# First layer norm: from two VectorE operations to two ScalarE activations with a bias made by VectorE

**Profile.** One profiled execution on the slowest core, in us unless ns is written; L12 is line 12 of the kernel. 1 busy time (PEld: TensorE's weight loads), 2 busy tenths in 40 slices (PEclk: granted clock), 3 DMA queues, 4 the chain that ended last, 5 costly groups with the idle time before them and its releaser, 6 DMA issues. The chain is left out here.

```text
span 3107.2 us, 53975 instructions
## 1 busy us (share of the span) xinstructions
PE 3002.0 (97%) x18808; PEld 2590.1 (83%) x18808; DVE 2212.1 (71%) x4136; ACT 1726.2 (56%) x3515; POOL 301.6 (10%) x260
## 2 busy tenths in 40 slices
PE   5999999999999999999669999999999999999999
PEld 5888888888888888888448988988988988988988
DVE  5999999999999999999685545545545545545544
ACT  4888888788787888888533323323323323323323
POOL 0111111111111111111100000000000000000000
PEclk9999999999999999999789999999999999999999
DMA  3122122212212212211510110110110110111110
GB/s 111 55 89 96 60 84 95 81 62 95 95 55 89 95 56 87 95 67 70 183 65 31 52 54 30 51 52 29 54 54 27 54 46 35 54 43 38 54 40 15
DMA packets 64336, 201.90 MB, mean 65 GB/s; under 512 B 9536, under 2 KB 10944, under 8 KB 54992
## 3 DMA queue, kind: packets, MB, share of 16 engines
q1 hardware_dynamic: 64224, 200.74, 18.0%
HBM read 149.86 MB, written 50.86 MB: 65 GB/s over the span
## 5 line engine op out<-in xcount | busy, mean ns | idle before, releaser
L1388 PE MATMUL q<-x2T_hi,fc 128*128 128x256 f32 x2048 | 519.2, 287 | 1.6 <-DVE zl L1550 1.0
L1389 PE MATMUL q<-x2T_lo,fc 128*128 128x256 f32 x2048 | 507.8, 281 | 0.0
L1400 PE MATMUL q<-proj,r_hi 128*128 128x512 f32 x1024 | 407.1, 398 | 0.0
L1400 PE MATMUL q<-proj,r_lo 128*128 128x512 f32 x1024 | 404.9, 395 | 0.0
L843 DVE SCALAR_TENSOR_TENSOR acc<-raw,cw,acc 128x256 f32<-128x256 f32 x960 | 392.7, 476 | 9.3 <-ACT acc L648 9.3
L1388 PEld LDWEIGHTS q<-x2T_hi,fc 128*128 128x128 f32 x2048 | 387.9, 189 | 2.3 <-DVE zl L1550 1.4
L109 PE MATMUL ps_x<-xnT_hi,w_hi 128*128 128x256 f32 x1280 | 387.4, 303 | 1.4 <-DVE xnT_lo L787 1.4
L1389 PEld LDWEIGHTS q<-x2T_lo,fc 128*128 128x128 f32 x2048 | 388.3, 190 | 0.0
L689 ACT ACTIVATE e_buf<-e_buf,cum 128x128 f32<-128x128 f32 x1024 | 325.5, 393 | 65.4 <-DMA e_buf<-acs_dram 65.4
L109 PE MATMUL ps_x<-xnT_hi,w_lo 128*128 128x256 f32 x1280 | 360.5, 282 | 0.0
L109 PE MATMUL ps_x<-xnT_lo,w_hi 128*128 128x256 f32 x1280 | 360.2, 281 | 0.0
(11 more groups left out here) (173 smaller groups left out, 6408.4 us busy)
## 6 DMA issues: line engine op xcount, KB each, us to landing
e_buf<-acs_dram SPq DMA_DIRECT2D x64, 1024.0 KB, 6.0
gated_dram<-y SPq DMA_DIRECT2D x64, 512.0 KB, 2.9
y_in<-gated_dram SPq DMA_DIRECT2D x32, 1024.0 KB, 6.1
x_in<-x_dram SPq DMA_DIRECT2D x32, 512.0 KB, 4.8
x<-x_dram SPq DMA_DIRECT2D x32, 512.0 KB, 3.6
out_dram<-o_buf SPq DMA_DIRECT2D x64, 256.0 KB, 2.0
w_raw<-w_in_dram SPq DMA_DIRECT2D x4, 1160.0 KB, 8.9
fc_src<-w_fc_dram SPq DMA_DIRECT2D x4, 1024.0 KB, 7.7
```

The source lines that it names most:

```text
L1388: pe.matmul(dst, w, xnT_hi[:, k, :], start=(k == 0), stop=False)
L1389: pe.matmul(dst, w, xnT_lo[:, k, :], start=False, stop=False)
L1400: ins = pe.matmul(ps_d[c][:, :], t[:, f, c * P:(c + 1) * P], proj[:, f, :], start=(f == 0 and t is r_hi), stop=(f == MF - 1 and t is r_lo))
```

**Starting point.**

- median of 3 runs: 3112.49 us (3112.22 to 3114.61)
- the profiled execution: 3108.97 us, its span 3107.2 us
- PE busy, 500 to 800 us: 295.78 of 300 us
- DVE busy, same stretch: 281.11 of 300 us
- ACT busy, same stretch: 245.23 of 300 us
- granted TensorE clock, same stretch: 1.00

**Task.**

```python
def _layernorm(x, axis=-1, eps=1e-05):
    m = jnp.mean(x, axis=axis, keepdims=True)
    v = jnp.var(x, axis=axis, keepdims=True)
    return (x - m) / jnp.sqrt(v + eps)
...
        zxbcdt = u @ in_proj_w.T              # u is the normalised x
        z, xBC, dt_raw = ...                  # 1024, 1280 and 16 columns
        xBC = jax.nn.silu(xconv)              # after a causal convolution of 4 taps
        dt = jax.nn.softplus(dt_raw + dt_bias)
        y = _ssd(xh, dt, A, Bm, Cm) + xh * D[:, None]     # chunks of 128 tokens
        y = y * jax.nn.silu(z)
        y = y * jax.lax.rsqrt(jnp.mean(y * y, axis=-1, keepdims=True) + EPS) * norm_w
        return y @ out_proj_w.T
...
    x = x + _L0_attn_ref(_layernorm(x), ...)
    x = x + _L0_ffn_ref(_layernorm(x), ...)
```

**Patch.** ScalarE writes xn as `x_in * rstd + shift`, in its queue behind the third z copy. The shift, `-mean * rstd`, is made by one small VectorE operation right behind `dt_second(n)`. VectorE's two `tensor_scalar` operations go.

```diff
+        shift = sb("shift", [P, 2, CH])
...
+                def normalise(u):                       # on ScalarE
+                    if not u.exists():
+                        return
+                    b = u.b
+                    wait(act, shift_ready, u, 1)
+                    wait(act, xnT_ps, u.back(1), CH)
+                    for c in range(CH):
+                        act.activation(xn[:, c, :], x_in[:, b, c, :], ACT.Identity,
+                                       bias=shift[:, b, c:c + 1], scale=rstd[:, b, c:c + 1]
+                                       ).then_inc(xn_ready.sem, 1)
...
                         softplus(n)
                         z_copy(n, 2)
+                        normalise(n.ahead(1))
                     decay_exp(u, 1, 2)
                     decay_exp(u, 1, 3)
...
-                def normalise(u):                       # on VectorE
+                def centre(u):
                     if not u.exists():
                         return
                     b = u.b
                     wait(dve, rstd_ready, u, 1)
-
-                    wait(dve, xnT_ps, u.back(1), CH)
-                    for c in range(CH):
-                        dve.tensor_scalar(xn[:, c, :], x_in[:, b, c, :], mv[:, b, c, 0:1],
-                                          rstd[:, b, c:c + 1], ALU.subtract, ALU.mult
-                                          ).then_inc(xn_ready.sem, 1)
+                    wait(dve, xn_ready, u.back(2), CH)
+                    dve.scalar_tensor_tensor(shift[:, b, :], mv[:, b, :, 0], -1.0, rstd[:, b, :],
+                                             ALU.mult, ALU.mult).then_inc(shift_ready.sem, 1)
...
                     mask(u, 1, 0)
                     if more:
                         dt_second(n)
+                        centre(n.ahead(1))
                     finish(u, 0)
                     from_state(u, 1, 0)
                     from_state(u, 1, 1)
-                    if more:
-                        normalise(n.ahead(1))
                     mask(u, 1, 1)
```

More of the change, by code:

```diff
@@ L275, in phase1 @@
         xn_ready = sig("xn_ready", 2)
+        shift_ready = sig("shift_ready", 1)
         xnT_ps = sig("xnT_ps", 2)
@@ L732, in _ @@
                 u0 = Unit(0, 0)
+                normalise(u0)
                 for c in range(CH):
@@ L742, in _ @@
                 softplus(u0)
+                normalise(u0.ahead(1))
                 for c in range(CH):
@@ L984, in _ @@
                 statistics(u0)
-                normalise(u0)
+                centre(u0)
                 for c in range(CH):
@@ L994, in _ @@
                 dt_second(u0)
-                normalise(u0.ahead(1))
+                centre(u0.ahead(1))
                 for c in range(CH):
```

**After the run.** Slower: a run takes 2.1% more time than it did.

The changed kernel takes 3177.84 us (3176.97 to 3178.23, 4 runs) against 3113.55 us (3112.22 to 3115.03, 4 runs): a ratio of 1.0208, 95% interval 1.0192 to 1.0224. It is slower by 64.3 us.

A forecast was written before the change was run, and what follows sets the result against it. The prediction took TensorE to bound phase 1: a 1.4 us mask delay less 0.3 us slack costs 1.1 us per unit or a little more, and 30 x 1.15 = 35 us gives 3147 us, range 3122 to 3166.

The forecast's parts named there:

- Both arrive together, so VectorE's saving is worth nothing: Ahead of the second mask in phase 1: VectorE and ScalarE arrive together, so taking 1.38 us per unit off VectorE gains nothing.
- ScalarE's delay is worth everything beyond a slack of 0.3 us: Ahead of the second mask: ScalarE's 1.4 us delay reaches TensorE less about 0.3 us, a net 1.1 us per unit.
- The slack that was read: Second xn transpose: VectorE's low part ended at 843.77, the transpose started at 844.09, read as about 0.3 us of slack.
- The mask starts some 1.4 us later: ScalarE's queue ahead of the second mask: new activations add about 1.1 us, their wait for the shift about 0.3 us.
- the predicted 35: Phase 1 in total: 30 units holding this step, 1.15 us lost in each, 35 us slower.
- TensorE's loss is the wait for the low part, ahead of the second transpose: At the second xn transpose: TensorE waits for the low part of VectorE's first transposed half, losing 1.1 us per unit.
- 1.1 us were forecast: TensorE's net loss per unit in phase 1: 1.4 us of mask delay less 0.3 us of slack, or a little more.
- the sum: Phase 1: 30 units times 1.15 us of TensorE waiting, 35 us in total, giving 3147 us.
- Only the 0.34 us wait goes: First xn transpose: the delay is hidden, 30 x 0.34 = 10 us gained, 3102 us; faster by over 0.2% given 0.11.

**Why the prediction had the side right and the time too low.**

The main cause of the measured 64 us is that ScalarE now delays the second mask (`mask(u, 1, 1)`, VectorE's multiplication of the last decay exponentials), by 1.76 us in one unit and 1.65 us in the next. It costs twice: about 44 us of waits of TensorE, and about 20 us because TensorE's clock, after such a wait, is at its lower level for some microseconds in eleven of 30 units. With five matmuls put into the wait, the kernel took 3155.64 us instead of 3177.84, although the wait itself stayed.

- "Both arrive together, so VectorE's saving is worth nothing": right. With VectorE's two operations put back beside the new activations the kernel took 3173.6 us, a ratio of 1.0202 where the change has 1.0208, and VectorE's wait ahead of the mask shrank from 3.02 to 1.59 us in a unit.
- "ScalarE's delay is worth everything beyond a slack of 0.3 us": right that every tenth of the delay counts, but the 0.3 us holds only on the mean, which is luck. With activations of 256 columns instead of 512 the delay was 0.42 us shorter, and a unit lost 0.4 to 0.5 us less. With 512 columns the waits cost 44 us, 1.47 us in a unit, for delays of 1.76 and 1.65 us; but a unit in which the clock stayed up lost 1.9 us and the next one 1.0 us. The slack that was read, 0.32 us from the end of VectorE's low part to the start of TensorE's transpose, was not all slack: in the changed kernel, where TensorE does wait for it, 0.15 us still lie between the two (875.63 to 875.78). A part of the difference between the two kinds of unit is the old wait for xn, some 0.35 us at the end of every second unit, which went; the rest stays open.
- "The mask starts some 1.4 us later": too small. The new activations were costed by a PSUM copy of 0.58 us that has no operands for each partition. With a bias and a scale read from SBUF they take 0.81 us, and delay the queue by 1.4 us for the pair instead of 1.1. A row of the trace before had the sign of it (L648, 561 ns): 128x256 with such operands took nearly as long as the copy of twice the columns. This made 44 us out of the predicted 35. The Trainium skill, page "ScalarE: Activation LUTs", section "What ACT_TABLE_LOAD costs", puts the price of each such pointer operand at about 93 ns; an estimate by its figures for 512 columns, 186 ns and 0.833 ns a column, is 0.80 us, and the trace agrees with 0.808. The row of the trace before:

```profile
L648 ACT ACTIVATE acc<-ps_x,cb,cw 128x256 f32<-128x256 f32 x320 | 162.0, 561 | 0.0
```

- "TensorE's loss is the wait for the low part, ahead of the second transpose": the place was only half right. The longer wait, 1.34 us in one unit and 0.88 us in the next, came ahead of the third group of matmuls by the masked exponentials, which stands just ahead of that transpose in TensorE's order: it needs ps_i, which VectorE frees by its addition right behind the delayed mask. Ahead of the transpose only 0.24 us were left. The two together, 1.58 and 1.11 us, stand where 1.1 us were forecast.
- The step that failed is the sum, which has waits alone, as if the work behind a wait ran as fast as before. The trace before showed a granted clock of 1.00 from 500 to 800 us, in the middle of phase 1; behind the new waits it fell to 1.2 GHz in eleven of 30 units, and by the granted clock 20.5 us more were lost than before. A unit that took 46.70 us without such a drop took 48.35 us with one. Filling the wait with five matmuls took away the drops behind it, and 22 us with them. The Trainium skill, page "TensorE: Matmul & The Clock Gate", section "A second HAM failure mode: psum-queue depth-cycling", tells of a kernel whose short pauses between groups of matmuls make the clock swing between its levels; the trace agrees, with 0.55 granted from 875 to 880 us right behind a wait of 1.34 us.
- "Only the 0.34 us wait goes", the way to the other side: it went, but it is 4.2 us in all, in 12 of 28 units, and not 0.34 us in each of thirty; and it shows in the time by itself only where nothing is added to ScalarE. With VectorE's operations cut to 8 columns and nothing new on ScalarE the kernel took 3107.59 us against 3111.68.

Why the drops come in some of the units and not in all, with the same waits in every second one, was not tried and stays open.

**What to carry to other kernels.**

Moving work off a busy engine pays only if that engine is the last to arrive: look at the first shared operation behind it, and compare the ends of both inputs; where they end together, the saving turns into idle time and the addition into delay. Cost an operation by a row with the same operands, not only the same size. And where the bound engine is TensorE at its full clock, a new wait has two prices: its length, and the slower work behind it when the clock falls.

**What the runs showed of the hardware that was not expected.**

- In a TensorE queue that is otherwise nearly full, waits of 1.34 us in one unit and 0.88 us in the next, with 0.24 us behind them, were followed by stretches at the lower clock in eleven of 30 units; with 256-column activations, where they were 0.9 and 0.5 us, in three; with the longer wait filled, in none. The kernel before has 13 waits of about 1.0 us ahead of the state update, and one of them was followed by a drop.
- The same drop, 3.4 us at 1.2 GHz instead of 2.4, made a unit 1.6 to 1.7 us longer where no later wait of TensorE could take it up, and in six of nine cases only 0.2 to 0.4 us where one could.
- Adding about 1.4 us of useless matmuls to each unit made the kernel 22 us faster than without them.
- A VectorE operation cut from 512 to 8 columns went from 0.54 only to 0.28 us.
